# Expert rows finished and scattered pass by pass, in a Perceiver layer with a mixture of experts

## What was changed

The residual rows, their probability and their token number now lie side by side (`x_ext`, 514 columns). Once the routing is known, GpSimd scatters them in sorted order to `sorted_rows` in DRAM, four scatters of 128 rows. In each pass GpSimd reads the 128 sorted rows back, behind the scatter of the previous pass, into `x_rows_w`; VectorE adds to them the bias times the probability at the end of the pass; ScalarE's output copy now scales by the probability; GpSimd adds the two and scatters the rows by token number straight to `out`. The gathers, the final VectorE operations and the stores of SyncE are gone. The sorting products run for sequences 0 and 1 over all four banks, then for 2 and 3. TensorE waits for the high rows, the high weights, the low rows and the low weights apart, each ahead of the term that needs it. Four matmuls on zeros at the very start are gone, and one of five matmuls ahead of the sorting.

```diff
-        zeros = work[:, 0:D]
+        pad_rows = work[:, 0:D + 2]
...
                 act.wait_ge(rows_sent, 16 * w + 16)
-                act.activation(y_out, bank[:, Y_BANK, :], ACT.Identity).then_inc(y_copied, 1)
+                act.wait_ge(sorted_sent, 16 * NB)
+                act.wait_ge(x_rows_ready, w + 1)
+                act.activation(y_out, bank[:, Y_BANK, :], ACT.Identity, scale=x_rows_w[:, D:D + 1]).then_inc(y_copied, 1)
...
             dve.tensor_copy(row_i, slot).then_inc(rows_ready, 1)
+            dve.tensor_copy(token, table("token")).then_inc(rows_ready, 1)
...
+            def bias_added(e, w):
+
+                dve.wait_ge(x_rows_loaded, 16 * w + 16)
+                dve.wait_ge(b2_loaded[e % NB2], 16 * (e // NB2 + 1))
+                dve.scalar_tensor_tensor(out=x_rows_w[:, 0:D], in0=b2_sb[e % NB2], scalar=x_rows_w[:, D:D + 1],
+                                         in1=x_rows_w[:, 0:D], op0=ALU.mult, op1=ALU.add).then_inc(x_rows_ready, 1)
...
                         block_relu(e, w, 1)
-            for b in range(NB):
-                dve.wait_ge(gathered[b], 16)
-                dve.scalar_tensor_tensor(out=x_sb[:, b, :], in0=y_tok[:, b, :], scalar=prob[:, b:b + 1],
-                                         in1=x_sb[:, b, :], op0=ALU.mult, op1=ALU.add).then_inc(result_ready, 1)
+                        bias_added(e, w)
...
+            for b in range(NB):
+                pool.indirect_dma_start(sorted_rows, bass.IndirectOffsetOnAxis(ap=row_i[:, b:b + 1], axis=0),
+                                        x_ext[:, b, :], None).then_inc(sorted_sent, 16)
+            pool.wait_ge(sorted_sent, 16 * NB)
...
+                        pool.wait_ge(y_copied, w + 1)
+                        pool.wait_ge(rows_sent, 16 * w + 32)
+                        pool.dma_start(x_rows_w, sorted_rows[bass.ds(first_row, P), :]).then_inc(x_rows_loaded, 16)
+                        pool.wait_ge(x_rows_ready, w + 2)
                         pool.wait_ge(y_copied, w + 2)
-                        pool.tensor_tensor(y_out, y_out, b2_sb[e % NB2], ALU.add).then_inc(y_added, 1)
+                        pool.tensor_tensor(y_out, y_out, x_rows_w[:, 0:D], ALU.add).then_inc(y_added, 1)
                         pool.wait_ge(y_added, w + 2)
-                        pool.dma_start(y_rows[bass.ds(first_row, P), :], y_out).then_inc(rows_sent, 16)
+                        pool.tensor_tensor(rstd, m_half, m_half, ALU.mult)
+                        pool.indirect_dma_start(out, bass.IndirectOffsetOnAxis(ap=x_rows_w[:, D + 1:D + 2].bitcast(U32), axis=0),
+                                                y_out, None, bounds_check=NB * LQ - 1, oob_is_err=False) \
+                            .then_inc(rows_sent, 16)
             pool.wait_ge(rows_sent, 16 * bounds[NE] + 32)
-            pool.tensor_tensor(rstd, m_half, m_half, ALU.mult)
...
-            for b in range(NB):
-                pool.indirect_dma_start(y_tok[:, b, :], None, y_rows,
-                                        bass.IndirectOffsetOnAxis(ap=row_i[:, b:b + 1], axis=0)) \
-                    .then_inc(gathered[b], 16)
...
-            pe.wait_ge(zeros_ready, 1)
-            keep_warm(4, zeros[:, 0:D])
             pe.wait_ge(qk_loaded, 32)
...
-            keep_warm(5, tab[:, 0:2 * P])
+            keep_warm(4, tab[:, 0:2 * P])
...
+            for batches in (range(0, 2), range(2, NB)):
+                for c in range(DCH):
+                    sorting(c, batches)
...
-                        pe.wait_ge(lo_ready, HALVED * w + halved(n))
+                        high_rows()
+                        pe.wait_ge(hi_ready, HALVED * w + halved(n))
...
                     for q, (kept, moved) in enumerate(terms):
+                        if n not in WHOLE and q == 2:
+                            low_rows()
+                        if n not in WHOLE and q == 4:
+                            pe.wait_ge(lo_ready, HALVED * w + halved(n))
```

More of the change, by code:

```diff
@@ L58 @@
 for _name, _n in (("ident", P), ("ones", P), ("cos_f", P), ("sin_f", P), ("cos_t", P), ("sin_t", P),
-                  ("pick", P + BL - 1), ("own", HG), ("earlier", P), ("iota", P), ("blocks", NB), ("rank_e", NE),
+                  ("pick", P + BL - 1), ("own", HG), ("token", NB), ("earlier", P), ("iota", P), ("blocks", NB), ("rank_e", NE),
                   ("before_e", (NE + 1) * NE)):
@@ L63 @@
 TABLE_COLS = _at
-COLS = 172
+COLS = 148
 K1 = 16
@@ L106, in perceiver_layer @@
     x_rows = x.rearrange("(b t) h -> t b h", t=P)
-    out_rows = out.rearrange("(b t) h -> t b h", t=P)
-    y_rows = nc.dram_tensor("y_rows", ((NB + 1) * P, D), F32, kind="Internal").ap()
+    sorted_rows = nc.dram_tensor("sorted_rows", ((NB + 1) * P, D + 2), F32, kind="Internal").ap()
     with ExitStack() as stack:
@@ L124, in perceiver_layer @@
         ring = sb("ring", [P, NSLOT + 2, 4096])
-        x_sb = sb("x_sb", [P, NB, D])
+        x_ext = sb("x_ext", [P, NB, D + 2])
+        x_sb = x_ext[:, :, 0:D]
+        x_rows_w = x_ext[:, 0, :]
         work_at = next_at()
@@ L207, in perceiver_layer @@
         hid = [work[:, 2048 + i * D:2560 + i * D] for i in range(2)]
-        y_tok = xn2
         w_hi = nc.alloc_sbuf_tensor_at("w_hi", [P, NSPLIT, 2, 512], F32R, offset=ring_at + NSLOT * 16384)
@@ L233, in perceiver_layer @@
         step_l, phase_c = times_c[:, 0:AH + BL], times_c[:, AH + BL:]
-        step_mag, step_ph = col(AH + BL), col(AH + BL)
+        step_mag, step_ph = col(AH + BL), step_l
         bn6, mv = col(6), col(2 * NB)
@@ L257, in perceiver_layer @@
         fmax = route(100, 4)
-        psum_e, prob = route(104, 4), route(108, 4)
+        psum_e = route(104, 4)
+        prob = x_ext[:, :, D:D + 1].rearrange("p b o -> p (b o)")
+        token = x_ext[:, :, D + 1:D + 2].rearrange("p b o -> p (b o)").bitcast(U32)
         rt1 = TABLES["sin_f"][0]
@@ L320, in perceiver_layer @@
         y_copied, y_added, rows_sent = sem("y_copied"), sem("y_added"), sem("rows_sent")
-        gathered = [sem(f"gathered{b}") for b in range(NB)]
-        result_ready, result_sent = sem("result_ready"), sem("result_sent")
+        sorted_sent, prob_ready = sem("sorted_sent"), sem("prob_ready")
+        x_rows_loaded, x_rows_ready = sem("x_rows_loaded"), sem("x_rows_ready")
         def weight_place(j):
@@ L413, in _ @@
             sp.dma_start(wq_sb, wq_t.rearrange("(e p) d -> p e d", p=P)).then_inc(qk_loaded, 16)
-            sp.dma_start(x_sb[:], x_rows).then_inc(x_loaded, 16)
+            sp.dma_start(x_sb, x_rows).then_inc(x_loaded, 16)
             sp.dma_start(tab[:], tables).then_inc(tab_loaded, 16)
@@ L485, in _ @@
                 next_b2(e)
-            for b in range(NB):
-                sp.wait_ge(result_ready, b + 1)
-                sp.dma_start(out_rows[:, b, :], x_sb[:, b, :]).then_inc(result_sent, 16)
-            sp.wait_ge(result_sent, 16 * NB)
         @block.scalar
@@ L1093, in _ @@
             dve.tensor_copy(row_i, slot).then_inc(rows_ready, 1)
-            one_ahead = [*h_copied, *t_filled, *h_relu, *h_lo_ready, y_added]
+            dve.tensor_copy(token, table("token")).then_inc(rows_ready, 1)
+            one_ahead = [*h_copied, *t_filled, *h_relu, *h_lo_ready, y_added, x_rows_ready]
             for i, s in enumerate(one_ahead + PARTS * [parts_used]):
@@ L1101, in _ @@
             link(dve.tensor_reduce(psum_e, lexp, AX, ALU.add))
-            link(dve.reciprocal(prob, psum_e))
+            dve.reciprocal(prob, psum_e).then_inc(prob_ready, 1)
             dve.memset(xs_t[:, :, NB * P:], 0.0).then_inc(pad_ready, 1)
@@ L1179, in inverse_root @@
                     .then_inc(rstd_ready, 1)
-            pool.memset(zeros, 0.0).then_inc(zeros_ready, 1)
-            pool.wait_ge(zeros_ready, 1)
+            pool.memset(pad_rows[:, 0:D + 1], 0.0).then_inc(zeros_ready, 1)
+            pool.memset(pad_rows[:, D + 1:D + 2], 1.0).then_inc(zeros_ready, 1)
+            pool.wait_ge(zeros_ready, 2)
             for i in range(2):
                 rows = slice(i * P // 2, (i + 1) * P // 2)
-                pool.dma_start(y_rows[NB * P:, :][rows], zeros[rows]).then_inc(rows_sent, 16)
+                pool.dma_start(sorted_rows[NB * P:, :][rows], pad_rows[rows]).then_inc(rows_sent, 16)
             pool.memset(a_tab[0:NS, :, steps_of(0, 1)], 1.0).then_inc(coarse_start, 1)
@@ L1192, in _ @@
                 inverse_root(k + 1)
+            pool.wait_ge(rows_ready, 2)
+            pool.wait_ge(prob_ready, 1)
+            for b in range(NB):
+                pool.indirect_dma_start(sorted_rows, bass.IndirectOffsetOnAxis(ap=row_i[:, b:b + 1], axis=0),
+                                        x_ext[:, b, :], None).then_inc(sorted_sent, 16)
+            pool.wait_ge(sorted_sent, 16 * NB)
             pool.wait_ge(windows_ready, 2)
-            bounds = [pool.value_load(win_i[0:1, e:e + 1], min_val=0, max_val=MAXW) for e in range(NE + 1)]
@@ L1196, in _ @@
```

(45 more changed lines are left out.)

## The program it belongs to

```python
def _L0_ffn_ref(x, w_gate, b_gate, W1, b1, W2, b2):
    ...
    logits = x_flat @ w_gate + b_gate
    probs = jax.nn.softmax(logits, axis=-1)
    route_p = jnp.max(probs, axis=-1)
    route_idx = jnp.argmax(probs, axis=-1)
    h = jnp.einsum('nd,edm->enm', x_flat, W1) + b1[:, None, :]
    h = jax.nn.relu(h)
    y = jnp.einsum('enm,emd->end', h, W2) + b2[:, None, :]
    n = b * t
    out = y[route_idx, jnp.arange(n)] * route_p[:, None]
    return out.reshape(b, t, d)
...
    x = x + _L0_ffn_ref(_layernorm(x, axis=-1), L0_ffn_w_gate, L0_ffn_b_gate, L0_ffn_W1, L0_ffn_b1, L0_ffn_W2, L0_ffn_b2)
```

## Baseline

| | |
|---|---|
| median of 3 runs (lowest, highest) | 441.27 us (439.25, 441.68) |
| the profiled execution, its span | 440.8 us, 439.1 us |
| TensorE matmul, busy | 402.3 us (92%) |
| VectorE, ScalarE, GpSimd, busy | 319.6 us (73%), 257.0 us (59%), 34.9 us (8%) |
| HBM read, written | 91.72 MB, 3.67 MB |
| 170 to 187 us (routing, sorting): TensorE busy, granted clock | 13.34 of 17.00 us, 0.80 |
| 264.5 to 290 us (about one pass): TensorE, VectorE, ScalarE, GpSimd busy | 25.30, 21.94, 19.15, 2.40 of 25.50 us |
| the same: granted clock, traffic | 1.00, 279 GB/s |
| 421.2 to 439.1 us (after the last product): TensorE, VectorE, GpSimd busy | 0.00, 3.00, 6.13 of 17.90 us |

### Its profile

The page is one execution under the profiler, slowest core; times in us unless marked ns, Lnnn a source line. Parts: engine busy times, 40 slices in busy tenths (PEclk is TensorE's granted clock), DMA queues, the critical chain, the costliest instruction groups (busy, mean ns, idle before and its releaser), DMA issues.

```text
span 439.1 us, 5615 instructions
## 1 busy us (share of the span) xinstructions
PE 402.3 (92%) x1660; PEld 280.6 (64%) x1660; DVE 319.6 (73%) x497; ACT 257.0 (59%) x388; POOL 34.9 (8%) x41
## 2 busy tenths in 40 slices
PE   5999999999999897799998999999999999999930
PEld 2855576577874356577775777767777776767710
DVE  2768767798441886579797597979889797988802
ACT  4779687773000021377686667968686796867600
POOL 2100000000000010000200202001020201002022
PEclk9799899999999997989999999999999999999995
DMA  8995382695519800100069998699898989600005
GB/s 244 414 424 184 137 294 90 223 347 195 193 48 405 312 1 6 37 15 0 0 215 355 357 406 320 199 383 368 324 355 346 351 327 373 231 1 25 1 24 191
DMA packets 33695, 95.72 MB, mean 218 GB/s; under 512 B 2690, under 2 KB 3330, under 8 KB 32132
## 3 DMA queue, kind: packets, MB, share of 16 engines
q1 hardware_dynamic: 30900, 91.61, 56.4%
q0 software_dynamic: 1136, 3.67, 2.4%
q10 hardware_dynamic: 1632, 0.11, 0.3%
HBM read 91.72 MB, written 3.67 MB: 217 GB/s over the span
## 4 chain that ended last, share of the span: by engine, by line
PE 64%; DVE 19%; issue 7%; ACT 4%; DMA 3%; POOL 1%; DVEq 0%; SPq 0%; POOLq 0%; ACTq 0%
PE bank L1463 29%; DVE w_lo L1135 12%; PE bank L1298 6%; PE bank L1279 5%; PE bank L1308 3%; DVE h_lo L1130 3%; PE bank L1232 2%; DMA ring<-in_wq_t 2%; DVE work L1122 2%; PE bank L1478 2%; PE bank L1344 2%; PE bank L1320 2%; PE bank L1287 2%; ACT ring L522 1%; PE bank L1224 1%
## 5 line engine op out<-in xcount | busy, mean ns | idle before, releaser
L1135 DVE TENSOR_TENSOR w_lo<-ring,w_hi 128x1024 fp32r<-128x1024 f32 x117 | 145.3, 1267 | 33.8 <-ACT w_hi L688 32.8
L688 ACT ACTIVATE w_hi<-ring 128x1024 fp32r<-128x1024 f32 x117 | 122.3, 1054 | 54.0 <-PE bank L1463 53.0
L1463 PE MATMUL bank<-w_hi,x_hi 128*128 128x512 f32 x144 | 49.2, 423 | 5.6 <-DVE x_lo L1149 3.2
L1463 PE MATMUL bank<-ring,work 128*128 128x512 f32 x108 | 49.9, 598 | 0.3
L1463 PE MATMUL bank<-w_hi,x_lo 128*128 128x512 f32 x144 | 45.2, 395 | 0.0
L1463 PE MATMUL bank<-w_lo,x_hi 128*128 128x512 f32 x144 | 44.9, 393 | 0.0
L1463 PEld LDWEIGHTS bank<-w_hi,x_hi 128*128 128x128 f32 x144 | 26.5, 190 | 14.6 <-issue 8.5
L1463 PE MATMUL bank<-w_hi,h_hi 128*128 128x512 f32 x90 | 33.4, 452 | 1.5 <-DVE h_lo L1130 1.5
L1203 POOL TENSOR_TENSOR small<-small,work 128x512 f32<-128x512 f32 x9 | 16.0, 1775 | 231.1 <-ACT small L694 231.1
L1463 PEld LDWEIGHTS bank<-ring,work 128*128 128x128 f32 x108 | 19.7, 189 | 20.1 <-issue 19.4
L1463 PEld LDWEIGHTS bank<-w_hi,x_lo 128*128 128x128 f32 x144 | 27.6, 192 | 6.1
(11 more groups left out here) (188 smaller groups left out, 590.3 us busy)
## 6 DMA issues: line engine op xcount, KB each, us to landing
ring<-in_w SPq DMA_DIRECT2D x32, 2048.0 KB, 10.9
ring<-in_ctx_turned SPq DMA_DIRECT2D x4, 2048.0 KB, 12.1
ring<-in_ctx SPq DMA_DIRECT2D x4, 2048.0 KB, 14.5
y_rows<-small POOLq DMA_DIRECT2D x9, 256.0 KB, 6.2
work<-in_b SPq DMA_DIRECT2D x8, 256.0 KB, 8.0
ring<-in_wq_t SPq DMA_DIRECT2D x1, 1024.0 KB, 9.2
x_sb<-in_x SPq DMA_DIRECT2D x1, 1024.0 KB, 11.7
out<-x_sb SPq DMA_DIRECT2D x4, 256.0 KB, 2.9
```

What stands on the lines that cost most here:

```text
L688: act.activation(w_hi[:, n % NSPLIT, :, :], weight_part(e, n), ACT.Identity).then_inc(hi_ready, 1)
L1135: dve.tensor_tensor(w_lo[:, n % NSPLIT, :, :], weight_part(e, n), w_hi[:, n % NSPLIT, :, :], ALU.subtract).then_inc(lo_ready, 1)
L1463: ins = pe.matmul(dst, kept, moved, start=start and g == 0 and q == 0, stop=stop and g == 1 and q == len(terms) - 1)
```

## Expected

The prediction took the expert passes as bound by TensorE, with the gain mainly behind the last product. It summed 441.27 - 11.0 (end) - 0.9 (finer waits) + 0.7 (late rows, scatters) = 430.1 us; predicted 430 us, range 426 to 435.

## On the chip

Faster: a run takes 3.2% less time than it did.

The kernel takes 426.31 us (median of 4 runs, 425.60 to 427.53) against 440.60 us of the kernel before beside it (439.25 to 441.68): a ratio of 0.968, 95% interval 0.964 to 0.972. On another chip the same pair gave 0.974 (0.969 to 0.979); the kernel before took 437.6 us there in the median of its seven fast runs (433.56 to 439.81), and four slow ones (440.42 to 442.25) are left out. The forecast was 430 us, range 426 to 435, faster. The profiled execution took 425.6 us, its span is 423.9 us.

A forecast was written before the change was run, and what follows sets the result against it.

The forecast's parts named there:

- The end: Behind the last product: only evacuation, addition and one scatter are left, so the span ends near 428.1, 11.0 us earlier.
- The finer waits help once: First pass: TensorE waited 3.25 us for the low half of the rows; products can begin about 0.9 us earlier.
- The 0.7 us allowed for the cost of the scatters: Passes and the stretch ahead of them: 0.7 us in all for late rows and four scatters ahead of the first pass.
- The reason that was feared, rows that come late: Each pass's end: scatter and read take some 11 us each, bias waits, TensorE held about 3 us; 451 us, slower 0.04.
- a read that was put at 6.2 us: In each pass: the residual rows' read behind the previous scatter, one of two transfers of about 6.2 us under weight traffic.
- Sorting in two steps: Sorting products ahead of the passes: counted as nothing, since all four banks still end together.

The follow-up runs named there:

- scatters alone: The kernel after with TensorE's whole program as before (waits at group heads, sorting bank by bank, all nine extra matmuls); 433.33 us, 0.988 of before.

## Review

### Why the forecast of the time was right, and two of its steps were not

The change saved 14.3 us, from 440.60 to 426.31 us. In the two profiled executions it is 15.2 us, and two places hold all of it. 10.2 us come from the end of the kernel, where a store, four gathers, four additions and four stores became one scatter. 4.9 us come from the nine passes, where three things add up: TensorE no longer waits at the head of its output products for low halves that it needs later (about 0.6 us in each pass), a stall of 2.3 us ahead of the third pass is gone, and the moved rows cost about 0.2 us in each pass. The times of six kernels show it, from the records of the profiled executions (us from the start of the span, which the page gives to 0.1 us; "one-hot" is where the sorting matrix begins to be made; "at the head" means that TensorE waits for all halves ahead of a group of products, as in the kernel before):

| kernel | one-hot | first product of the passes | last output copy | between the two | behind it |
|---|---|---|---|---|---|
| before | 174.13 | 187.21 | 421.17 | 233.96 | 17.9 |
| scatters alone | 174.76 | 188.93 | 425.62 | 236.69 | 7.7 |
| finer waits alone | 172.60 | 185.21 | 411.75 | 226.54 | 17.9 |
| after, all waits at the head | 174.27 | 187.93 | 423.92 | 235.99 | 7.7 |
| after, only the output products wait at the head | 174.94 | 188.52 | 422.28 | 233.76 | 7.6 |
| after | 174.59 | 187.17 | 416.24 | 229.07 | 7.7 |
| after, on another chip | 175.19 | 188.78 | 416.62 | 227.84 | 7.7 |

**The end: right.** The forecast took 11.0 us from the time behind the last product, by the old rows for the copy, the addition and one gather. It is 10.2 us: 17.9 us before, 7.7 us after. The copy starts 0.1 us later behind the products, it and the addition took 0.69 and 1.26 us, the scatter was issued 0.85 us behind the addition, and the span ended 4.7 us after that, 0.8 us more than the landing of a gather that was put there.

**"The finer waits help once": wrong, and the largest miss.** The forecast saw one wait of 3.25 us ahead of the first pass and counted 0.9 us; it took the passes themselves as bound by TensorE, with nothing to win. Put into the kernel before by themselves, the waits took it from 438.08 to 431.66 us, a ratio of 0.985 (0.977 to 0.994), and the passes from 233.96 to 226.54 us, 7.4 us. Nearly all lies elsewhere than forecast. Each middle pass shrank from 25.50 to 24.95 us, and the third, 28.07 us before, lost a stall besides. With the wait for the low hidden rows alone put back at the head of the output products, the kernel after went from 25.12 to 25.74 us per pass and took 432.11 us. So the gain per pass comes from two of the four blocks of output products in a pass: the first, which reads no low half at its beginning, and the third, whose low half is not ready in time.

The step that failed was to take a TensorE that shows almost no idle time as one that does not wait. In the middle pass before, the profile shows 0.17 us of idle at the third output block and 25.30 of 25.50 us busy; yet 0.55 us could be taken out. At that block of the kernel after, the time from the transposes to the next product was 0.75 us with the wait put back, and 0.35 us without it; more than half of the 0.40 us counted as busy. The Trainium skill, "Perfetto Trace Analysis", section "Tensor Engine Instruction (MATMUL, LD_WEIGHTS)", says that the end of a matmul in the profile is estimated from its size and not observed. By that, short waits behind a matmul are covered by its modelled end. The trace agrees: 25.57 of 25.74 us of a pass are busy with the wait, all of 25.12 us without it.

**In the first pass, where the gain was forecast, there was none in the whole change.** TensorE started at 187.17 us, where it had at 187.21, though the high half of the rows was complete 1.9 us earlier. A half is not what holds it there. Ahead of the passes TensorE reads the nine pass boundaries into registers one by one, and in every kernel but the kernel before its first product follows 1.4 us behind the end of the last of these reads (1.7 us in the kernel before). So the wait for the low half cost about 0.3 us and not 0.9. These are the reads before and after: count, shortest, median and longest in ns, first and last start.

```profile
L1491 PEldq TENSOR_LOAD <-icols x9: 295/307/492, 179.7 to 185.2; - x9
```

```profile
L1517 PEldq TENSOR_LOAD <-icols x9: 293/313/932, 178.9 to 185.5; - x9
```

From the first to the last they took 5.8 us in both kernels without the scatters ahead of the passes and 6.7 to 7.2 us in all kernels with them. GpSimd issues the four scatters in the same stretch (180.08 to 186.00 us in the kernel after). How a scatter could lengthen a read, no run shows.

**The 0.7 us allowed for the cost of the scatters: too small.** The scatters alone gave 433.33 us, 0.988 of before, 4.8 us and not the 10.2 us of the end. In its profiled execution 2.7 us were lost in the passes and 1.1 us ahead of them (13.08 us from the sorting matrix to the first product before, 14.17 with the scatters); with TensorE's waits all at the head in the kernel after, which took the same time, it was 2.0 and 0.6 us. The rest of the gap is not traced: the profiled execution of the kernel before took 440.8 us, and its median beside these runs was 438.08 us. The reason that was feared, rows that come late, did not occur: the bias operation never waited, and a read that was put at 6.2 us landed in 3.2. What it cost instead is the later first product, by the longer reads of the boundaries, and 0.24 us in each middle pass (25.50 to 25.74 us). The first pass is not longer through the scatters. From its first product to the output copy at the start of the second pass it took 28.43 us before and 28.41 us with the scatters and all waits at the head; 29.81 us with the scatters alone, where the granted clock stayed at 0.50 (1.2 GHz) until 195.0 us and not 190.9. In the middle passes the products take 395 ns and not 391, also where little is transferred (400 to 411 us of the kernel after, with the DMA engines 10% busy). With 32 unused bytes put behind the residual rows, so that the split rows lie 64 bytes further than before and not 32, 395 ns and 25.12 us per pass stayed. The reason is open.

**Sorting in two steps: right.** With the scatters and all waits at the head the kernel took 433.24 us with it and 433.33 us without; five extra matmuls went at the same step, so this is the price of both.

So 430 us came near 426.3 partly by luck. Forecast were 11.2 us of gain; the profiled executions show 15.2. Of that the end gave 0.8 us less than forecast and the start of the first pass 0.9 us less. The passes, for which nothing was put down but a cost of 0.7 us, gave 4.9 us, and these are the rest of two misses that partly cancelled: 7.4 us from the finer waits alone, less 2.0 to 2.7 us lost with the scatters alone.

**The stall of the third pass** was in all three kernels in which the hidden products wait at their head, and in none of those in which they don't. It is a branch and not a wait for data. The second expert has no rows in this run, so TensorE branches over its loop. The branches by expert, in the kernel before and in the kernel after (count, shortest, median and longest in ns, first and last start):

```profile
L1495 PEldq COMPARE_BRANCH  x8: 67/72/6872, 186.3 to 390.5; - x8
```

```profile
L1521 PEldq COMPARE_BRANCH  x8: 68/69/358, 186.6 to 386.2; - x8
```

The branch over the second expert is the longest: 6.87 us before and 5.99 and 6.69 us in the two others with the stall, but 0.36 us in the rest. For the first part of the long branch TensorE still works off products issued ahead of it, and then it idles. In the three slow cases a 16 KB load of instructions falls inside the branch; before, it is this one, at 239.32 us, 2.5 us ahead of the branch's end (the queue's transfers between 239 and 241 us: count, MB, share):

```profile
q8 instruction: 1, 0.02, 3.4%
```

In the kernels without the stall that queue's load came some 25 us ahead of the branch, at 207.5 to 211.0 us, and none fell inside it. The Trainium skill, "Runtime: NRT & Kernel Launch", section "Instruction fetch mechanics", says that a taken branch to code outside the fetched window stalls until that code is loaded. The trace agrees, with 6.87 us where the load falls inside the branch and 0.36 us where it came earlier; the trace does not name the engine that the queue serves. The finer waits make TensorE's code longer, and that this moved the load ahead of the branch is an inference: no run moves the code alone. If it is so, about 2.5 of the 7.4 us that the waits gave in the passes are luck of where the code lay.

### What to carry to other kernels

A wait belongs ahead of the first instruction that reads the operand, not at the head of the group. Its price is the distance from the work before it to the work behind it, compared with the same place where nothing is waited for; idle time on an engine with modelled ends was too low here. A serial end of small transfers is worth moving into the passes, where its transfers find room, if what it starts early is looked at as well: here the four scatters ahead of the first pass fell into the stretch in which TensorE reads the pass boundaries. When a change has several parts, run each by itself: the sum here was near, its terms were not. And when an engine idles with all its data ready, look at its branches and at the instruction queue before the data.

### What the runs showed of the hardware

- 128 rows scattered by index from SBUF to DRAM took a median of 7.7 us to land under weight traffic and 4.7 us from issue to the end of the span in a quiet stretch; 256 KB read back in one plain transfer landed in 3.2 us.
- GpSimd spent 1.82 us on issuing a scatter in the passes and 1.02 us at the end, where VectorE was quiet; its addition took 1.68 us and 1.26 us at the same two places.
- Products of the same shape at a granted clock of 1.00 took 391 ns in two kernels and 395 ns in five others, much the same with the DMA engines 94% and 10% busy; placing the split rows 64 bytes further and not 32 changed nothing.
- One read of a pass boundary by TensorE took 0.29 to 0.32 us behind the first (0.5 us) in the kernels without the four scatters, and up to 0.7 to 1.1 us while GpSimd issued them.
- TensorE's branch over an expert without rows took 6.0 to 6.9 us where a 16 KB load of instructions fell inside it, and 0.36 us where that load had come some 25 us earlier.
